# A two-layer graph network: weight products in row halves with fills in the lead-in, and row copies in front of the turns in the update stage

**Profile.** One profiled execution on the slowest core, in us unless ns is written; L12 is line 12 of the kernel. 1 busy time (PEld: TensorE's weight loads), 2 busy tenths in 40 slices (PEclk: granted clock), 3 DMA queues, 4 the chain that ended last, 5 costly groups with the idle time before them and its releaser, 6 DMA issues. The chain is left out here.

```text
span 3850.4 us, 69855 instructions
## 1 busy us (share of the span) xinstructions
PE 3109.3 (81%) x16216; PEld 2051.0 (53%) x16382; DVE 2411.9 (63%) x5801; ACT 1836.2 (48%) x6535; POOL 2971.5 (77%) x2003
## 2 busy tenths in 40 slices
PE   7778787777788878888777887777875888898987
PEld 4467666666666666666666666666652222222222
DVE  4347555555555555555555555555553888898887
ACT  4224433343334333334333333443333888888886
POOL 1237888888888888888888888888875888888887
PEclk9989888888888887788888888887856999999998
DMA  8426555555555555555555555555564111111010
GB/s 229 132 68 127 113 113 112 113 115 108 116 112 112 111 116 113 105 111 115 115 111 110 112 114 113 113 112 114 114 111 77 26 36 32 36 36 42 26 31 15
DMA packets 418707, 369.60 MB, mean 96 GB/s; under 512 B 84920, under 2 KB 373345, under 8 KB 418064
## 3 DMA queue, kind: packets, MB, share of 16 engines
q0 software_dynamic: 159552, 136.26, 24.4%
q1 hardware_dynamic: 255216, 216.53, 21.2%
q10 hardware_dynamic: 3552, 12.34, 0.8%
HBM read 238.50 MB, written 126.42 MB: 95 GB/s over the span
## 5 line engine op out<-in xcount | busy, mean ns | idle before, releaser
L765 POOL DMA_INDIRECT sums<-msg_late,idx_now x831 | 1363.1, 1640 | 267.9 <-issue 215.3
L753 POOL DMA_INDIRECT gathered<-table,src_i x831 | 848.5, 1021 | 403.2 <-issue 293.7
L1126 PEld LDWEIGHTS acc<-hot,msg 128*96 128x96 f32 (+1 forms) x6680 | 861.2, 202 | 493.5 <-issue 480.0
L1126 PE MATMUL acc<-hot,msg 128*96 128x64 f32 (+1 forms) x6680 | 867.4, 283 | 212.5 <-issue 146.5
L1022 ACT ACTIVATE msg_late<-msg_ps 128x160 f32<-128x160 f32 x831 | 249.9, 301 | 1319.3 <-PE msg_ps L1152 1234.7
L819 DVE TENSOR_TENSOR msg<-w_ps,gathered 128x256 f32<-128x256 f32 x418 | 177.2, 424 | 990.2 <-DMA gathered<-table,src_i 698.2
L1407 ACT ACTIVATE y_terms<-ym,sums_in 125x64 f32<-125x64 f32 x3200 | 682.7, 466 | 126.0 <-PE ym L1485 125.4
L1152 PE MATMUL msg_ps<-window,turned_sb 80*128 80x160 f32 x1662 | 489.9, 383 | 29.4 <-ACT turned_sb L1028 24.2
L1109 PE MATMUL w_ps<-fc,hid 128*128 128x448 f32 x836 | 495.8, 682 | 0.6 <-ACT hid L1006 0.6
L1145 PE MATMUL turned_ps<-same,hot_late 128*80 128x128 f32 x1662 | 379.4, 316 | 0.0
L1343 POOL TENSOR_TENSOR half<-terms 125x1024 f32<-125x1024 f32 x100 | 235.6, 2356 | 138.4 <-DVE terms L1548 131.2
(11 more groups left out here) (191 smaller groups left out, 4348.1 us busy)
## 6 DMA issues: line engine op xcount, KB each, us to landing
src_rows<-in_src SPq DMA_DIRECT2D x167, 320.0 KB
window<-maps SPq DMA_DIRECT2D x831, 50.0 KB
maps<-maps SPq DMA_DIRECT2D x50, 390.6 KB
es<-in_edge_t SPq DMA_DIRECT2D x84, 192.0 KB
gathered<-table,src_i POOLq DMA_INDIRECT x831, 2.6
sums<-msg_late,idx_now POOLq DMA_INDIRECT x831
sums<-zeros ACTq DMA_DIRECT2D x24, 500.0 KB, 4.4
es<-in_edge_t SPq DMA_DIRECT2D x84, 128.0 KB
```

The costliest lines, as they stand in the source:

```text
L753: pool.indirect_dma_start(gathered[:, n % BT, :], None, d["table0"][:, :], bass.IndirectOffsetOnAxis(ap=e["src_i"][:, n:n + 1], axis=0)) \
L765: pool.indirect_dma_start(d["sums1"][t % TABLES][:, :], bass.IndirectOffsetOnAxis(ap=e["idx_now"][:, g % 3, k:k + 1], axis=0), msg_late[:, ...
L1126: mm = pe.matmul(acc[0:m, c, :, ds(off, WIN)], msg[:, n % MSGS, col:col + m], hot[:, g % 2, k, 1:5, :], start=False, stop=(k == G - 1), sk ...
```

**Starting point.**

- time, median of 3: 3846.34 us (3845.99 to 3855.2)
- time of the profiled execution: 3852.2 us
- span of the profile: 3850.4 us
- granted TensorE clock, mean: 0.856
- TensorE matmuls busy: 3109.3 us (81%)
- VectorE busy: 2411.9 us (63%)
- ScalarE busy: 1836.2 us (48%)
- GpSimd busy: 2971.5 us (77%)

**Task.**

```python
        # first layer (L0), 106250 edges, 6250 nodes
        hid = jax.nn.silu(edge_scalars @ fc_w1 * _inv(R))
        w = hid @ fc_w2 * _inv(FC_HID)
        w1, w2, w3, w4, w5 = jnp.split(w, [64, 128, 160, 192], axis=-1)
        es = h_s[edge_src]
        ev = h_v[edge_src]
...
        m_s1 = w1 * es * e0
        m_s2 = w4 * jnp.einsum('eci,ei->ec', ev, e1) * _inv(3)
        m_v1 = (w2 * es)[:, :, None] * e1[:, None, :]
        m_v2 = w3[:, :, None] * ev * e0[:, :, None]
        m_v3 = w5[:, :, None] * jnp.cross(ev, e1[:, None, :]) * _inv(2)
        mid_s = jnp.concatenate([m_s1, m_s2], axis=-1)
        mid_v = jnp.concatenate([m_v1, m_v2, m_v3], axis=1)
...
        agg_s = jax.ops.segment_sum(mid_s, edge_dst, num_segments=n) * inv_nn
        agg_v = jax.ops.segment_sum(mid_v, edge_dst, num_segments=n) * inv_nn
...
        # second layer (L1)
        xj = node_features[col]
        s = xj[:, :64]
        v = xj[:, 64:].reshape(e, 32, 3)
        m0 = s @ Wm_ss * dist * INV8 + jnp.einsum('eui,ei->eu', v, r_vec) @ Wm_vv * (INV_SQRT3 * INV_SQRT32)
        m1 = (s @ Wm_sv)[:, :, None] * r_vec[:, None, :] * INV8 + jnp.einsum('eui,uw->ewi', v, Wm_vs) * dist[:, :, None] * INV_SQRT32
...
        agg = jax.ops.segment_sum(msg, row, num_segments=n)
        a0 = agg[:, :64]
        a1 = agg[:, 64:].reshape(n, 32, 3)
        xs = node_features[:, :64]
        xv = node_features[:, 64:].reshape(n, 32, 3)
        u0 = jnp.einsum('nu,nv,uvw->nw', xs, a0, Wu_ss) * INV64 + jnp.einsum('nui,nvi,uvw->nw', xv, a1, Wu_vv) * (INV_SQRT3 * INV32)
        u1 = jnp.einsum('nu,nvi,uvw->nwi', xs, a1, Wu_sv) * INV_SQRT2048 + jnp.einsum('nui,nv,uvw->nwi', xv, a0, Wu_vs) * INV_SQRT2048
...
    h = jnp.maximum(_layernorm(x, axis=-1), 0.0)
    x = x + _L0_gnn_ref(h, ...)
    h = jnp.maximum(_layernorm(x, axis=-1), 0.0)
    x = x + _L1_gnn_ref(h, ...)
    return x
```

**Patch.** The weight product of a pair of tiles, before one matmul over 128 rows with 448 columns, becomes two matmuls over 64 rows with 224 columns each, into two PSUM banks. The tile of weights is no longer double: the next pair's product waits for VectorE's products of the pair before. The offsets of a group are loaded into registers two steps before the group instead of in `begin_group`, and in the lead-in one or three matmuls of zeros are put in front of each group's start. In the update stage, the turns stand behind the row copy and in front of the contraction, and the operation numbers at which they happen go up by one; ScalarE's loop goes by the same table `TURNS`.

```diff
--- before.py
+++ after.py
@@ -162,7 +162,7 @@
                     es=sb(layer, "es", [128, HIDA + HIDB]), hid=sb(layer, "hid", [128, HIDA + HIDB]),
                     gathered=sb(layer, "gathered", [TE, BT, C]), hot=sb(layer, "hot", [TE, 2, G, 5, WIN]),
                     msg=sb(layer, "msg", [TE, MSGS, MSG]),
-                    acc=ps(layer, "acc", [128, 4, 4, GWIN]), w=ps(layer, "w_ps", [128, 2, 2, 256]),
+                    acc=ps(layer, "acc", [128, 4, 4, GWIN]), w=ps(layer, "w_ps", [128, 2, 512]),
                     hm=ps(layer, "hid_ps", [128, 512]),
 
                     src_rows=sb(layer, "src_rows", [TE, 2, G, TE], I32), same=sb(layer, "same", [TE, 2, G, TE]),
@@ -817,12 +817,12 @@
                         dve.wait_ge(s["gathered"][slot + t], 16 * (n // BT) + 16)
                 to = n % MSGS
                 dve.tensor_tensor(msg[:, to:to + 2, 0:2 * S].rearrange("p t (w c) -> p t w c", w=2),
-                                  w[0:TE, pair % 2, :, 0:2 * S].rearrange("p t (w c) -> p t w c", w=2),
+                                  w[0:TE, :, 0:2 * S].rearrange("p t (w c) -> p t w c", w=2),
                                   spread(gathered[:, slot:slot + 2, 0:S], 2, 2), ALU.mult)
                 for t in range(2):
                     dve.tensor_tensor(
                         msg[:, to + t, 2 * S:MSG].rearrange("p (i w c) -> p i w c", i=3, w=3),
-                        spread(w[0:TE, pair % 2, t, 2 * S:W5].rearrange("p (w c) -> p w c", w=3), 1, 3),
+                        spread(w[0:TE, t, 2 * S:W5].rearrange("p (w c) -> p w c", w=3), 1, 3),
                         spread(gathered[:, slot + t, S:C].rearrange("p (i c) -> p i c", i=3), 2, 3),
                         ALU.mult).then_inc(s["products"], 1)
 
@@ -1104,10 +1104,20 @@
             def weights(pair):
                 body, p = divmod(pair, 5)
                 pe.wait_ge(s["hid_act"], 2 * body + (1 if p < 3 else 2))
-                if pair >= 2:
-                    pe.wait_ge(s["products"], 2 * (pair - 1))
-                pe.matmul(w[0:TE, pair % 2, :, 0:W5], hid[:, TE * p:TE * p + TE], b["fc2"][:, :, :],
-                          start=True, stop=True).then_inc(s["w_mm"], 1)
+                if pair >= 1:
+                    pe.wait_ge(s["products"], 2 * pair)
+                for t in range(2):
+                    mm = pe.matmul(w[0:TE, t, 0:W5], hid[S * t:S * t + S, TE * p:TE * p + TE],
+                                   b["fc2"][S * t:S * t + S, t, :], start=True, stop=True)
+                mm.then_inc(s["w_mm"], 1)
+
+            def offsets(g):
+                packed = pe.value_load(e["packed_off"][0:1, g:g + 1])
+                return [nc.s_assert_within(packed // 64 ** k % 64, 0, GWIN - WIN) for k in range(G)]
+
+            def fill_wait(n):
+                for _ in range(n):
+                    pe.matmul(turned_ps[:, :], e["zeros_b"][:, 0:128], e["zeros_b"][:, :], start=True, stop=True)
 
             def begin_group(g):
                 pe.wait_ge(s["evacuated"], g)
@@ -1116,8 +1126,6 @@
                               e["zeros_b"][:, 0:128], e["zeros_b"][:, :], start=True, stop=False,
                               skip_group_check=True)
                 pe.wait_ge(s["onehots"], g + 1)
-                packed = pe.value_load(e["packed_off"][0:1, g:g + 1])
-                return [nc.s_assert_within(packed // 64 ** k % 64, 0, GWIN - WIN) for k in range(G)]
 
             def scatter(n, off):
                 g, k = n // G, n % G
@@ -1191,6 +1199,7 @@
                 mm.then_inc(s["turned_b"], 1)
 
             pe.wait_ge(s["ready"], 1)
+            off_next = offsets(0)
             for step in range(FIRST, LAST):
                 u = step - LAG
                 for blk, k in stage_at.get(step, ()):
@@ -1218,8 +1227,13 @@
                     weights(step // 2 + 1)
                 if 0 <= step < NG * G:
                     if step % G == 0:
-                        off = begin_group(step // G)
+                        if u + 2 < 0:
+                            fill_wait(1 if step % 2 == 0 else 3)
+                        begin_group(step // G)
+                        off = off_next
                     scatter(step, off[step % G])
+                    if step % G == G - 2 and step // G + 1 < NG:
+                        off_next = offsets(step // G + 1)
 
 
 PARTS = slice(0, 112), slice(112, TB)
@@ -1252,7 +1266,7 @@
 
     FILLS = (("y", 0), ("m", 0), ("y", 1), ("y", 2), ("m", 1), ("y", 3))
     Y_AT, M_AT, TERMS_AT = (0, 2, 0, 2), 1, {2: (0, 1), 3: (2,), 5: (3, 4)}
-    TURNS, TOTAL_AT, CLOSE_AT, WIDEN_AT = {12: 0, 15: 1, 18: 2, 21: 3}, 9, 10, 9
+    TURNS, TOTAL_AT, CLOSE_AT, WIDEN_AT = {13: 0, 16: 1, 19: 2, 22: 3}, 10, 10, 9
     with ExitStack() as ctx:
         w_ss, w_vv, w_sv, w_vs, sel_v = u["w_ss"], u["w_vv"], u["w_sv"], u["w_vs"], u["sel_v"]
         parts, h_node, kept, hs_t = u["parts"], u["h_node"], u["kept"], u["hs_t"]
@@ -1508,6 +1522,12 @@
                     for h in range(OPS):
                         b, at = divmod(h, PERIOD)
                         copy_rows(OPS * c + h + 1)
+                        if c > 0 and h == TOTAL_AT:
+                            turn_total(c - 1, fills, turns)
+                            closed += 1
+                        if c + 1 < CHUNKS and h in TURNS:
+                            turn_sums(c + 1, TURNS[h], fills)
+                            turns += 1
                         contract(OPS * c + h)
                         if b < blocks(c):
                             kind, k = FILLS[at]
@@ -1516,12 +1536,6 @@
                             else:
                                 vector_matrix(NB * c + b, k, turns, closed)
                                 fills += 1
-                        if c > 0 and h == TOTAL_AT:
-                            turn_total(c - 1, fills, turns)
-                            closed += 1
-                        if c + 1 < CHUNKS and h in TURNS:
-                            turn_sums(c + 1, TURNS[h], fills)
-                            turns += 1
                 turn_total(CHUNKS - 1, fills, turns)
 
             @block.vector
```

**Effect.** Run time went up by 5.2%.

The changed kernel took 4047.3 us (median of 4 runs, 4040.43 to 4054.02), the kernel before 3846.16 us beside it. The ratio is 1.0519, 95% interval 1.0494 to 1.0544: 5.2% slower.

A forecast was written before the change was run, and what follows sets the result against it. GpSimd was taken to bound most of the edge stage and TensorE the lead-in; the update stage would slip behind ScalarE's copy. 3846 - 17 - 10 - 20 + 139 = 3938 us, with some given back 3935 us, range 3880 to 3990.

The forecast's parts named there:

- The steady edge stage: Most of the edge stage: GpSimd sets the pace at 3.28 us a pair, so cheaper weight products and one buffer less change nothing.
- The lead-in: Before the scatter-adds, gathers follow TensorE: row halves give -17 us, earlier offsets and fills perhaps another -10 us.
- The row copy ahead of the turn on TensorE: Update stage: VectorE's product no longer waits behind the turn, -20 us over 12 chunks.
- The copy behind the scaling: Update stage: ScalarE's copy waits for the 3.58 us scaling; the vector product slips about 2.9 us at 48 turns, +139 us.
- TensorE's new pauses may cost clock as well: Update stage: pauses on TensorE may also lower its clock; no size was given.
- Some of the slip is given back where engines catch up: Update stage: part of the slip is recovered, taking the sum from 3938 to 3935 us.

**Why the prediction was right in direction and wrong in size.**

The main cause of the 5.2% is one place in ScalarE's order. The table of turns went up by one, ScalarE's loop goes by the same table, and its copy of the turned sums thereby fell behind the scaling of a scalar matrix. TensorE's next vector product needs that copy, so TensorE stood still for about 3.19 us at each of 48 turns. With the copy put back ahead of the scaling, and all else of the change kept, the kernel took 3813.1 us in place of 4047.3 us; with the copy moved behind the scaling in the kernel before, and nothing else, it took 4060.4 us (one run) in place of 3848.6 us.

The prediction was 3935 us with a range of 3880 to 3990. It had the mechanism and the direction, and put too little on the main term. Of the 112 us between forecast and measurement about 95 are that term, and about 11 are gains that came out smaller than forecast. Point by point:

- **The steady edge stage: paced by GpSimd, unchanged by cheaper weight products.** Right. GpSimd did 670 DMAs in 1100 us after and 671 before. TensorE's clock there fell from 0.83 to 0.75 and its busy time rose from 888 to 942 us, and the stretch from the first to the last scatter-add did not grow (2632.7 us, before 2635.9). With the single buffer for the weights TensorE now waits 70.8 us in front of its weight products over the whole program; that cost nothing in this stretch either.
- **The lead-in: -17 us from weight products in row halves, and about -10 us from fills and the earlier load of offsets.** Right as a sum. The new edge stage with the update stage of the kernel before took 3819.9 us against 3848.6 us, 29 us less; in the four traces with the new edge stage the first scatter-add came 17 to 30 us earlier. A pair of tiles took 0.70 us of TensorE where it took 1.25 us. The Trainium skill's page "TensorEngine Tiling (Array Packing)", under "Gotcha 1: PSUM Pressure", says that different row tiles have to write to different PSUM banks; the change obeys it by giving each half a bank, and no run here puts both halves into one bank. That the halves share their time the trace does show: in the lead-in 112 records of 426 ns on average, 48 us if they ran one behind another, lie in 19.5 us of busy time. How much of the sum is fills, offsets or halves was not measured apart.
- **The row copy ahead of the turn on TensorE: -20 us.** Too large. With the new order on TensorE, and the copy ahead, the kernel took 3813.1 us, with the old order 3819.9 us, and their update stages 904.2 and 913.9 us: 7 to 10 us, with intervals of the times that overlap. Of VectorE's wait in front of its product 23.5 us went in 700 us of this stage, but its wait for GpSimd grew by 12.4 us. With the new order TensorE still stood 29.0 us in front of 10 closing turns, down from 43.1 us.
- **The copy behind the scaling: 48 x 2.9 us = +139 us.** This is the step that failed, by its size. From the last scatter-add on, the changed kernel took 1135.2 us, and 904.2 us with the copy put back ahead: 231 us, 4.8 us a turn. The forecast took one scaling of 3.58 us less a slack of about 0.7 us that no row gave; as the cost of the pause alone it was about right: with matmuls of zeros in the pauses, which raised the clock from 0.83 to 0.93, the loss was 143 us, 3.0 us a turn.
- **"TensorE's new pauses may cost clock as well".** Said, but with no price, and it carried the rest. Behind each of the later turns' pauses of 3.19 us the vector product took 2.07 us for 1.13, the row copy 0.60 for 0.38, the contraction 1.93 for 1.05 and the scalar product 1.96 for 1.13. Together that is 2.9 us of TensorE a pause. All four lie in the loop that now sets the pace: scalar product, scaling on ScalarE, copy, vector product, row copy, contraction, next scalar product. At least 88 us went this way. Rows to price it, as an estimate, were in the trace of the kernel before, behind the longer pause at a closing turn:

```profile
3332.71 1.07 PE L1451 MATMUL ym<-ident,total_t 64*125 64x64 f32 x4 [4.28 <-issue]
3333.71 0.60 PE L1464 MATMUL rep<-parts_in,sel_v 96*128 96x500 bf16 x1
3334.23 1.93 PE L1473 MATMUL total<-prod,w_vv 128*64 128x500 f32 x2
...
3336.09 2.07 PE L1499 MATMUL ym<-w_vs,a_s 64*125 64x512 f32 x4
```

- **"Some of the slip is given back where engines catch up".** Wrong. VectorE's wait in front of its product grew from 53.6 to 282.9 us, ScalarE waited 354.2 us for scalar products, and the chunks grew by 18.9 us each (closings of chunks 88.7 us apart, before 69.9). Nothing in these figures shows time given back.

The Trainium skill, in "TensorE: Matmul & The Clock Gate" under "What's actually happening", says that the throttled state is the default "and activity releases the throttle". The trace agrees in the update stage: the slow groups stand behind the pauses, and zeros in the pauses raised the clock by 0.10. The lead-in is less plain: from 225 to 250 us TensorE was busy 22.9 of 25 us in one trace and 22.0 in another of the same edge code, and the granted clock was 1.00 in the one and 0.80 in the other. What decides between them stays open.

**What to carry to other kernels.**

Where two engines walk through the same schedule by a shared table, shifting an entry changes each engine's order against its own other work; check, for each engine that reads the table, what the moved item now stands behind. A wait that is added to a closed loop between two engines can be paid in every round, as it was here. Where the trace already shows slow matmuls behind a pause, add what they cost there to the price of a new pause: here the lower clock made at least 1.8 us on top of 3.0 us, on average over the 48 turns.

**What the runs showed of the hardware.**

The speed of the lead-in was not the same from trace to trace of the same edge code. Two traces kept a granted clock of 1.00 up to 250 us and reached the first scatter-add at 270.6 and 271.0 us; two others show 0.80 from 225 us on and reached it at 284.3 and 282.5 us, though TensorE was about as busy as in the first two (22 to 23 of 25 us). Part of the gap, 5.5 of 13 us between one of each kind, is older than 225 us. Two traces of the old edge code both reached it at 301.1 us.

Slow matmuls stood behind pauses of several lengths in the update stage: behind 4.28 us in the kernel before, 3.19 us in the changed one, and also behind 2.91 us at a closing turn of the kernel with the copy ahead (contraction 1.93 us, vector product 2.07 us).

In the steady edge stage, from 900 to 2000 us, TensorE's granted clock was lower with the new edge code (0.75, and 0.73 with the update stage of before, against 0.83), and its busy time was higher, 942 and 961 us against 888, although the weight products had become cheaper: they are 196.9 us of it before and 138.8 us after. The matmuls that sum messages, which the change leaves alone, took 302 ns each against 286. GpSimd kept its pace. Which part of the edge code lowers the clock was not measured. A busy share by itself says little of how much work an engine has.
